# Products that nobody reads on TensorE while the last six routing scatters are issued and land

## What was changed

GpSimd adds one to a new semaphore behind each of the last six scatters of a half (the tiles 29, 30 and 31, two scatters each). TensorE, ahead of its first `turn`, waits for each of the six counts in turn and issues five products behind each; then it waits until all scatters have landed and issues six more. Each product takes the bf16 identity as weights and the same identity, four times, as 512 columns, and writes the PSUM bank that the second chunk's `down` later overwrites. No one reads what they write. The same is done in both halves.

```diff
+            paced, PACED = sm("paced"), 6
+
+            def hold_clock(pe, bank, count):
+                for _ in range(count):
+                    pe.matmul(bank[:, 0:4 * P].rearrange("p (n f) -> p n f", f=P), identb[:, :],
+                              bcast(identb[:, :], 1, 4), start=True, stop=True)
+
             def route_tensor(pe):
...
                                 Z2[:, j, :], None, bounds_check=E * CAP - 1, oob_is_err=False)\
                                 .then_inc(scattered, 16)
+                            if j >= NT - PACED // 2:
+                                pool.sem_inc(paced, 1)
...
+                for r in range(PACED):
+                    pe.wait_ge(paced, r + 1)
+                    hold_clock(pe, py[1], 5)
+                pe.wait_ge(scattered, 16 * 2 * NT)
+                hold_clock(pe, py[1], 6)
                 turn(0, 0)
                 up(0, 0)
                 turn(0, 1)
```

## The computation

```python
x = x + 0.5 * _L0_ffn_ref(_layernorm(x), ...)       # first half
x = x + _L0_attn_ref(_layernorm(x), ...)
x = x + 0.5 * _L0_ffn_ref(_layernorm(x), ...)       # second half

# inside _L0_ffn_ref, after its attention; N = 4096 tokens, H = 128, 8 experts, FFN = 512
x = _ln(hidden_after_attn, ln2_weight, ln2_bias).reshape(-1, H)
probs = jax.nn.softmax(x @ router_weight, axis=-1)
top_p, top_i = jax.lax.top_k(probs, 2)
top_p = top_p / jnp.sum(top_p, -1, keepdims=True)
...
padded_tokens = jnp.zeros((N_EXP * cap + 1, H)).at[slot].set(x[tok_id])[:-1]
exp_in = padded_tokens.reshape(N_EXP, cap, H)        # cap = 1280
act = jax.nn.gelu(jnp.einsum('ech,ehf->ecf', exp_in, moe_w1), approximate=False)
exp_out = jnp.einsum('ecf,efh->ech', act, moe_w2).reshape(N_EXP * cap, H)
weighted = exp_out * padded_probs[:, None]
moe = jnp.zeros((N, H)).at[padded_ids].add(weighted)
return hidden_after_attn + moe.reshape(S, B, H)
```

## The kernel as it stood

| | before |
|---|---|
| time, median of 3 | 1089.13 us (1087.61 to 1090.7) |
| profiled execution, its own time | 1090.08 us |
| its span in the profile | 1088.3 us |
| TensorE busy | 850.0 us (78%) |
| VectorE busy | 794.4 us (73%) |
| GpSimd busy | 455.4 us (42%) |
| ScalarE busy | 428.3 us (39%) |
| scatters, L783 | 128, together 167.8 us |
| mean granted clock of TensorE | 0.876 of full speed |

### Profiler output for the unedited kernel

The page is one execution under the profiler, slowest core; times in us unless marked ns, Lnnn a source line. Parts: engine busy times, 40 slices in busy tenths (PEclk is TensorE's granted clock), DMA queues, the critical chain, the costliest instruction groups (busy, mean ns, idle before and its releaser), DMA issues. The chain is left out here.

```text
span 1088.3 us, 22050 instructions
## 1 busy us (share of the span) xinstructions
PE 850.0 (78%) x6765; PEld 657.3 (60%) x6765; DVE 794.4 (73%) x2452; ACT 428.3 (39%) x802; POOL 455.4 (42%) x514
## 2 busy tenths in 40 slices
PE   5777756359999958799999999787775626999990
PEld 3444435249999925466666666444543525999990
DVE  6599999525555689788888887569999952555564
ACT  4544332212222356755555556464433221222320
POOL 2011767735554513334333334101176862555451
PEclk9888778669999978799999999898877866999996
DMA  9699011023322243622221110000000102332226
GB/s 197 100 256 251 29 33 57 20 54 95 95 77 65 74 155 101 191 61 61 60 60 60 51 54 18 2 0 1 1 31 33 47 17 60 91 96 64 71 68 231
DMA packets 116882, 83.95 MB, mean 77 GB/s; under 512 B 18286, under 2 KB 106070, under 8 KB 115280
## 3 DMA queue, kind: packets, MB, share of 16 engines
q1 hardware_dynamic: 104736, 66.35, 24.3%
q0 software_dynamic: 9216, 12.40, 3.6%
q10 hardware_dynamic: 2864, 4.40, 1.1%
HBM read 42.74 MB, written 46.73 MB: 82 GB/s over the span
## 5 line engine op out<-in xcount | busy, mean ns | idle before, releaser
L1041 POOL DMA_INDIRECT answers<-prodQ,answer_at x160 | 155.4, 971 | 169.4 <-DVE prodQ L1014 122.4
L783 POOL DMA_INDIRECT queue<-Z,put_at x128 | 167.8, 1311 | 73.1 <-issue 46.2
L973 ACT ACTIVATE prodQ<-pair 128x1024 f32<-128x1024 f32 x80 | 81.9, 1024 | 257.7 <-PE pair L935 257.7
L935 PE MATMUL pair<-prodQ 128*128 128x256 f32 x640 | 158.9, 393 | 2.8 <-ACT prodQ L973 1.6
L1214 DVE TENSOR_REDUCE kT<-bank 128x3 f32<-128x384 f32 x256 | 134.8, 552 | 29.4 <-PE bank L1206 21.9
L945 PE MATMUL bank<-prodQ 128*128 128x128 f32 x1280 | 156.1, 275 | 0.0
L945 PEld LDWEIGHTS bank<-prodQ 128*128 128x128 f32 x1280 | 149.8, 192 | 0.1
L982 DVE TENSOR_SCALAR prodQ<-bank,lnp 128x256 f32<-128x256 f32 x80 | 43.5, 544 | 134.6 <-PE bank L924 134.6
L1565 POOL TENSOR_SCALAR_AFFINE_SELECT prodV<-prodV 128x512 f32<-128x512 f32 x128 | 81.6, 638 | 140.5 <-ACT prodV L1690 140.3
L935 PEld LDWEIGHTS pair<-prodQ 128*128 128x128 f32 x640 | 119.8, 198 | 18.3 <-ACT prodQ L973 2.3
L1690 ACT ACTIVATE prodV<-pair 128x768 f32<-128x768 f32 x128 | 103.5, 811 | 55.6 <-PE pair L1592 55.1
(11 more groups left out here) (230 smaller groups left out, 1709.1 us busy)
## 6 DMA issues: line engine op xcount, KB each, us to landing
queue<-blank SPq DMA_DIRECT2D x2, 5280.0 KB, 36.1
prodQ<-queue SPq DMA_DIRECT2D x80, 132.0 KB, 2.5
answers<-blank SPq DMA_DIRECT2D x2, 4096.0 KB, 29.3
prodQ<-in_L_ffn_moe_w_dram SPq DMA_DIRECT2D x32, 256.0 KB, 3.2
prodQ<-q_parts SPq DMA_DIRECT2D x33, 128.0 KB
V<-answers SPq DMA_DIRECT2D x16, 256.0 KB, 6.8
prodQ<-k_parts SPq DMA_DIRECT2D x22, 128.0 KB
answers<-prodQ,answer_at POOLq DMA_INDIRECT x160, 2.2
```

Source lines behind the costliest of these rows:

```text
L783: pool.indirect_dma_start(queue, bass.IndirectOffsetOnAxis(ap=put_at[:, j, k:k + 1], axis=0), Z2[:, j, :], None, bounds_check=E * CAP - 1, ...
L935: ins = pe.matmul(st_ps[b][:, :, :].rearrange("p a c -> p (a c)")[:, f * CH:(f + 1) * CH], w1s[u][:, f * P:(f + 1) * P], xeT[b], start=Tru ...
L973: act.activation(hidden[q % 2].rearrange("p a b -> p (a b)"), st_ps[q % 2][:, :, :].rearrange("p a c -> p (a c)"), ACT.Gelu).then_inc(h_re ...
L1041: pool.indirect_dma_start(answers, bass.IndirectOffsetOnAxis(ap=answer_at[q % NCH][:, a:a + 1], axis=0), ye[q % 2][:, a * D:(a + 1) * D], ...
```

## Measured

Faster: a run takes 0.68% less time than it did.

| | before | after |
|---|---|---|
| time, median of 5 | 1089.69 us (1087.61 to 1092.01) | 1081.81 us (1080.6 to 1084.2) |
| ratio | | 0.9932, 95% interval 0.991 to 0.9954 |
| profiled execution, its own time | 1090.08 us | 1080.6 us |
| its span | 1088.3 us | 1078.9 us |
| mean granted clock of TensorE | 0.876 | 0.891 |

What follows compares the result with a forecast made beforehand. It took TensorE, starting at low clock, as the limit of the experts' stage. Gains of 4.1 and 0.8 us less 0.4 made 4.5 us a half, 9 in all: 1080 us, predicted as 1080.5, range 1077.5 to 1087.

Steps and rivals of the forecast that it cites:

- Which products do it: Ahead of each half's first chunk, six paces and the landing give over 8 us; about 5 us of work restores TensorE's clock.
- Off the path: At each half's start, the added products end within the first chunk's load of 2.54 us, off the path.
- GpSimd's steps: Semaphore steps of GpSimd between the last scatters land on the path; 0.4 us a half allowed.
- The two `up`: At full clock, the first two `up` products of each half give back 2.07 + 2.05 = 4.1 us.
- The steps between them: Small transposes and the first `down` between the first `up` products, slow so far, give 0.8 us more a half.
- The idle time ahead of the first `up`: About 2 us idle after the last added product might drop the clock again, leaving the time near 1084 or 1089 us.

## Review

### Why the prediction was right, and where its steps missed

The forecast was 1080.5 us, between 1077.5 and 1087; measured were 1081.81 against 1089.69 before. The main cause is the one it named: the experts of each half used to begin at half clock, and now TensorE's clock is at its full level when the first chunk's `up` (its products with the first weights) starts. The first two `up` of each half take 1.99 us each in place of 3.78 to 3.80, and from the start of the load to the third `up` each half is 4.1 to 4.3 us shorter. With the same 36 products cut to 4 columns, and every wait and count kept, the kernel took 1089.36 us beside 1089.26: the work itself is what counts; the waits and the order of the instructions alone gain nothing.

- **Which products do it: missed.** The forecast counted on one stretch of over 8 us: thirty products paced by GpSimd's counts beside the last six scatters, and right behind them the six that wait until all scatters have landed. GpSimd's counts ran ahead of its scatters: in the run with 4 columns they came 0.62 us apart, with the sixth at about 214.6 us, while the scatters ran 1.28 us apart and the last began at 222.17. So in the changed kernel the thirty products were over 3.55 us before the landing, the clock rose amid them and fell again near 222.9, and the six behind the landing had to raise it a second time. With the thirty alone the kernel took 1089.9 us beside 1089.26; with the six alone, 1082.79 beside 1083.06 for the whole change on the same chip. Five sixths of the added products do nothing for the time that these runs could measure.
- **That the six sufficed is in part luck.** Nothing in the forecast has six products raise a low clock by themselves; from an earlier stretch it took some 5 us of work for that, and the six last 2.74. The clock rose 2.8 to 3.9 us after they began, and in one profile, of the kernel with the six alone, only near 229.04, with the first `up` at 229.03.
- **Off the path: missed by little.** The added products were to end within the load of 2.54 us. The six run at half clock and take 2.74 us, so in the second half they, not the load, stand on the chain. It costs next to nothing: from the landing to the first `up` it is 3.97 us (898.96 to 902.93) where it was 3.92 (904.06 to 907.98).
- **GpSimd's steps: too dear.** The forecast allowed 0.4 us a half for the counts. The scatters around them still start 1.28 us apart, as before, so the counts cost nothing that shows.
- **The two `up`: mis-sized.** It set the full-clock price at 1.73 us, from an `up` in the steady loop, and so 4.1 us a half. An `up` that starts after a wait takes 1.99, so the two give 3.6 us a half.
- **The steps between them: too dear.** For the small transposes (`turn`) and the first `down` (products with the second weights) between the `up` steps the forecast added 0.8 us a half. In the second half, from the end of the first `up` to the start of the second it is 1.00 us where it was 1.18, and from the end of the second to the start of the third 2.01 where it was 2.38: 0.55 us together.
- **The idle time ahead of the first `up`:** the forecast feared that the clock would fall there again. It did not in any profile with the six products behind the landing: after the six and the `turn`, TensorE waited 0.64 us for VectorE, and the `up` took 1.99 us.

The Trainium skill's page "TensorE: Matmul & The Clock Gate", section "Loop structure matters more than you think", says that a long wait for a DMA leaves TensorE's clock low for the products behind it. The trace agrees: with the thirty products alone, 6.18 us without work up to the first `turn` were followed by an `up` of 3.78 us.

The Trainium skill's page "TensorE: Matmul & The Clock Gate", section "Wait — 56ns, not 53.3ns?", gives 426.7 ns from start to start for products of 512 columns at the low clock. The trace agrees: in the changed kernel the weight loads of the six products behind the landing follow each other by 0.43 us (224.35 and 224.78).

The sum came out close because the misses pulled both ways: in the second half 3.6 and 0.55 us gained and 0.05 lost make the 4.1 us, where the forecast had 4.1 and 0.8 less 0.4. The halves gain 8.4 us by the trace, the medians differ by 7.9, and in a second timing on another chip by 6.5. The projections between the halves, where the kernel with the six alone took 75.3 us in one profile and 72.2 in another, may be part of that spread; they took 72.2 both before and after the change, so they have no part in the 9.4 us by which those two profiles differ.

### What to carry to other kernels

When an engine waits for a transfer and then starts at half clock, look at what it does in the last microseconds before its first real work: here thirty products raised the clock, and 3.55 us of idleness behind them were enough to lose it. Put such filler behind the event that ends the wait and within the next transfer's time, as the six do but for 0.2 us (2.74 against the load's 2.54), and size it by what it takes at the low clock. Whether fewer than six would do, and whether six always do, was not tried. A count that is to mark the progress of GpSimd's scatters should be checked in the trace against the scatters themselves, or be taken from their landing.

### What the runs showed that was not expected

GpSimd passed its semaphore increments well ahead of the scatters that stand before them in its program: with the added products cut to 4 columns, so that TensorE answers each count at once, they came 0.62 us apart against 1.28, and the sixth some 7.5 us before the last scatter began (214.6 against 222.17).

The clock rose after very different stretches of work. In the changed kernel's first half it rose 5.3 us into the thirty products (210.69 to about 216.0) but 2.8 us after the six began (223.52 to about 226.3). With the six alone, behind 15.57 us of idleness, it took 2.9 us in one profile and 3.9 in another (225.18 to about 229.04). In the kernel before, the window from 230 to 235 us was still at 0.50 throughout with TensorE busy for 4.22 of its 5 us, and the second `up` from 233.75 on ran its 3.78 us at the low level; the clock rose near 238.1, 9.4 us after the first `up` began. What sets this was not tried.
